# Maxima subtracted by matrix products and exponentials over whole banks in a chain of six attentions

## Chip, cores and metric

One Trainium2 chip, all 8 cores, one launch. Each core takes two of the 16 batches and reads all the weights. The metric is device microseconds of the slowest core. Each engine is named by its short name: PE (TensorE), ACT (ScalarE), DVE (VectorE), POOL (GpSimd), SP (the DMA queue used here).

## The reference

For each of 16 batches, x is 128 tokens x 256 features, float32, and so is the context. Eight layers follow one another: cross-attention 0 (RMS norms, batch mask), attention 1 (weight mask: exponentials are multiplied by it, and 1e-9 is added to their sum), attention 2 (self, quantised), attention 3 (cross, quantised), a gated feed-forward, attention 4 (cross), attention 5 (self, pair mask), a feed-forward of 1024 hidden features. All attentions have 16 heads of 16 features:

```python
scores = q @ k^T * 16**-0.5 (+ mask)
p      = exp(scores - max(scores)) / sum(exp(scores - max(scores)))
out    = (p @ v) @ Wo + bo + x
# attentions 2 and 3 only: q, k, v, p go through fake quantisation, p as
# clip(round(p / dw), 0, 255) * dw with dw = 1/255
```

## The kernel before

**Tiling.** The two batches (0 and 1) of a core are two chains of the same stages, interleaved. All of x is [128 tokens, 256] and stays in SBUF. The eight PSUM banks are four per batch. The 16 heads are dealt into four chunks of four heads; the scores of a chunk fill one bank (128 queries x 4 heads x 128 keys). Two chunks make a half, which is 128 rows of the turned output. Features are stored so that a strip of 32 rows (two heads of 16, one of them masked to zero in the keys) serves one chunk: `score` (L723) issues for each half kt of the features four matmuls, one per strip and bank, which run side by side in the rows of PE's array. A float32 matmul appears in the trace as two records, a transpose as one.

**Order.** Each engine runs its own in-order stream. All streams are cut from one list, `SCHEDULE` (L224 to L284), that a planner wrote out: an entry is batch, stage and number, as `0exp2`. Each engine's section walks the list and issues its own part of the stage (`steps`). So the list fixes the order in every queue; semaphores fix the data. The weights come through SP's queue in the order of their use, once, ahead of the work.

**One float attention, per batch.** `queries`, `score`, then per chunk c: `max` (DVE, L1159, the negated maximum of four heads out of PSUM), `clamp` (DVE, L1167, only with a mask), `exp` (ACT, L926, four instructions of one head each, because each head has its own bias, the negated maximum), `flip` (PE, L739, four transposes of the probabilities back into the bank), `first` (ACT, L941, the bank to SBUF as probT; in attention 1 `evac` L1211 on DVE, which multiplies by the transposed mask), `values` (PE, L752). `total` (DVE, L1221) sums the exponentials of a chunk. Per half follow `denom` and `inv_denom` (DVE), `spread` (POOL, L1364), `spin` (PE, L772), `spin_keep` (ACT, L947) and `settle` (DVE, L1249): the inverse sums are widened to 128 columns, transposed and multiplied into the output. Attention 1 gets its sums from a column of ones in the values; its output is copied (`lift`), transposed back (`back`), multiplied (`share`) and transposed again (`attend`, `att_keep`). Masks enter as a bf16 product with the identity under the scores (`mask`, L695).

**One quantised attention, per batch.** `exp` also gives the sum of each head (`accum_out`, L935). `invert` and `scale` (DVE) make one factor a head; chunks 0, 1 and 2 are multiplied on POOL (`weigh`, L1357), chunk 3 on DVE (`press`, L1192). `round` (DVE, L1202) rounds by adding and subtracting 1.5 x 2^23 into bf16. `flip` transposes bf16, `evac` (DVE, L1211) clips at 255, `values` follows.

**Fillers.** `rest` and `churn` (L845, L856) are products of ones into a bank that nobody reads, 8 and 6 of them.

**Feed-forward.** `gate`, `up`, `gelu` (ACT, another table than the exponential), `mix` (DVE), `down`.

Of the kernel before, what the change touches and what calls it, by code (L numbers as in the profile page):

```python
# [13 lines left out]
P = 128  # L14
BATCHES, S, D, H = 16, 128, 256, 16
B = BATCHES // CORES
DH = D // H
KT = D // P
NC = 4
# [12 lines left out]
SUMS = DH  # L32
WEIGHED = (0, 1, 2)
# [33 lines left out]
class Attention:  # L67


    def __init__(self, index, weights, kv, pre_g, pre_b, bq=None, bk=None, bv=None, bias=None,  # L70
# [11 lines left out]
        self.guard = {"batch": (1e-30, ALU.max), "weights": (1e-9, ALU.add)}.get(mask)  # L82

        self.weighted = mask == "weights"
        self.summed = not self.quantised and not self.weighted

    def taken_by_act(self, c):
        return self.summed
# [64 lines left out]
def softmax_and_values(p):  # L153

    if p.quantised:
        return ("score0 score1 max0 clamp0 exp0 max1 clamp1 exp1 invert0 scale0 weigh0 max2 clamp2 exp2 invert1 scale1 weigh1 "
                "round0 flip0 max3 clamp3 exp3 evac0 invert2 scale2 weigh2 round1 flip1 values0 evac1 invert3 press3 round2 flip2 "
                "values1 evac2 round3 flip3 values2 evac3 values3").split()
    stages = ("mask1 mask3 mask0 mask2 score0 score1 max0 clamp0 exp0 max1 clamp1 exp1 flip0 max2 clamp2 evac0 exp2 "
              "flip1 max3 clamp3 values0 evac1 exp3 flip2 values1 evac2 flip3 values2 evac3 values3").split()  # L160
    left_out = {None: ["mask0", "mask1", "mask2", "mask3", "clamp0", "clamp1", "clamp2", "clamp3"], "batch": ["mask1", "mask2", "mask3"]}.get(p.mask, [])
    stages = [stage for stage in stages if stage not in left_out]
    if p.summed:
        stages = [stage.replace("evac", "first") for stage in stages]
        for c in range(NC):
            stages.insert(stages.index("exp%d" % c) + 1, "total%d" % c)
    return stages


def round_of_statistics(kind, rms):  # L170
# [4 lines left out]
NUMBERED = ["mask", "score", "max", "clamp", "exp", "invert", "scale", "weigh", "press", "round", "flip", "first", "evac", "values", "q", "q_keep", "q_widen", "k_keep", "gate",  # L175
            "denom", "inv_denom", "lift", "back", "share", "total", "spread", "spin", "spin_keep", "settle", "up", "gelu", "mix", "down"]
# [7 lines left out]
def settling(p):  # L184

    guard = ["denom"] if p.guard else []
    if p.summed:
        return [step + half for half in "01" for step in guard + ["inv_denom", "spread", "spin", "spin_keep", "settle"]]
# [1240 lines left out]
```

## Time and profile before

| | us |
|---|---|
| median of 3 runs | 188.83 |
| lowest, highest | 186.29, 189.26 |
| span of the profiled execution, slowest core (core 1) | 184.4 |
| spans of the 8 cores | 181.0 to 184.4 |
| busy: PE, DVE, ACT, POOL | 157.9, 135.1, 116.8, 39.9 |

The span runs from the first to the last instruction of a core. The time of a run also holds what lies around it; the median of the runs is 4.4 us above this span. The time of the profiled execution itself is not listed apart from its span.

### The profile page before, as it was taken

How to read it: one execution, taken by the hardware profiler on the slowest of the kernel's cores; microseconds unless marked ns; L12 is line 12 of the kernel's file. 1: busy time of each engine (PE TensorE's matmuls, PEld its weight loads, DVE VectorE, ACT ScalarE, POOL GpSimd, SP SyncE). 2: the span in 40 equal slices, each digit the busy share in tenths (PEclk: the TensorE clock that was granted, in tenths of full speed). 3: DMA queues.
4: the chain of work that ended last, by engine and by line, in shares of the span. 5: the costliest groups of instructions: out<-in, count | busy, mean ns of one | idle time of the engine just before them, and what ended most of it. 6: DMA issues, size and time to landing. Idle time of an engine off the chain costs nothing.

```text
span 184.4 us, 3784 instructions; the slowest of 8 cores (181.0 to 184.4 us)
## 1 busy us (share of the span) xinstructions
PE 157.9 (86%) x1319; PEld 116.9 (63%) x1319; DVE 135.1 (73%) x428; ACT 116.8 (63%) x394; POOL 39.9 (22%) x66
## 2 busy tenths in 40 slices
PE   1599999999978736968877998999997999899994
PEld 1185676765636612754546995899665667569893
DVE  5368999689977969789797777664839669993300
ACT  0505898259713899956945991279569429996340
POOL 6211002130023143521602441110141220110400
PEclk9969999999999995597899999999999999999999
DMA  5849651619962429300000000000000000000000
GB/s 103 206 97 302 225 194 48 198 51 293 316 256 79 166 68 338 109 0 4 0 0 2 5 0 0 0 4 2 0 4 0 0 0 5 0 4 0 0 28 28
DMA packets 7306, 14.44 MB, mean 78 GB/s; under 512 B 1016, under 2 KB 5624, under 8 KB 6904
## 3 DMA queue, kind: packets, MB, share of 16 engines
q1 hardware_dynamic: 6704, 13.85, 24.2%
q10 hardware_dynamic: 584, 0.36, 0.9%
q8 instruction: 10, 0.16, 0.3%
q14 instruction: 8, 0.07, 0.1%
HBM read 13.95 MB, written 0.26 MB: 77 GB/s over the span
## 4 chain that ended last, share of the span: by engine, by line
PE 53%; ACT 24%; DVE 15%; issue 3%; DMA 2%; POOL 2%; DVEq 0%
ACT prob L938 9%; PE ps L631 8%; PE ps L818 8%; ACT prob L935 8%; PE ps L801 6%; PE ps L670 5%; PE ps L749 5%; PE ps L734 4%; PE ps L833 4%; PE ps L768 4%; PE ps L684 2%; DVE neg_max_raw L1165 2%; DMA ident<-in_ident 2%; DVE probT L1216 2%; POOL rstd L1340 2%
## 5 line engine op out<-in xcount | busy, mean ns | idle before, releaser
L938 ACT ACTIVATE prob<-ps,neg_max 128x128 f32<-128x128 f32 x128 | 35.0, 412 | 2.5 <-DVE neg_max L1176 1.3
L935 ACT ACTIVATE prob<-ps,neg_max,d_score 128x128 f32<-128x128 f32 x64 | 28.4, 485 | 5.8 <-DVE neg_max L1174 5.7
L1165 DVE TENSOR_REDUCE neg_max_raw<-ps 128x4 f32<-128x512 f32 x40 | 26.3, 680 | 2.1 <-PE ps L734 1.7
L818 PE MATMUL ps<-hT,w 128*128 128x128 f32 x192 | 22.5, 276 | 0.5 <-ACT hT L911 0.5
L818 PEld LDWEIGHTS ps<-hT,w 128*128 128x128 f32 x192 | 22.0, 192 | 1.2 <-ACT hT L911 1.1
L1340 POOL TENSOR_TENSOR rstd<-moments,power 128x1 f32<-128x1 f32 x14 | 7.8, 558 | 59.0 <-DVE moments L1073 59.0
L749 PE MATMUL ps<-ident,prob 128*128 128x128 f32 x128 | 19.1, 281 | 1.3 <-ACT prob L938 1.1
L631 PE MATMUL ps<-hT,weights 128*128 128x128 f32 x128 | 18.3, 289 | 1.4 <-DVE hT L1148 0.9
L631 PEld LDWEIGHTS ps<-hT,weights 128*128 128x128 f32 x128 | 16.3, 197 | 4.1 <-DVE hT L1148 1.6
L749 PEld LDWEIGHTS ps<-ident,prob 128*128 128x128 f32 x128 | 14.0, 141 | 5.6 <-ACT prob L938 3.6
L1361 POOL TENSOR_TENSOR prob<-prob,prob_scale 128x512 f32<-128x512 f32 x12 | 12.6, 1047 | 20.6 <-DVE prob_scale L1189 20.6
L911 ACT ACTIVATE hT<-ps,fvec 128x128 f32<-128x128 f32 x14 | 6.4, 459 | 15.0 <-PE ps L684 15.0
L801 PE MATMUL ps<-weights,attT 128*128 128x256 f32 x48 | 14.8, 437 | 1.0 <-DVE attT L1254 0.7
L1225 DVE TENSOR_REDUCE sums<-prob 128x4 f32<-128x512 f32 x24 | 15.5, 670 | 0.1
L935 ACT ACTIVATION_READ_ACCUMULATOR prob<-ps,neg_max,d_score 128x1 f32 x64 | 14.8, 231 | 0.0
L945 ACT ACTIVATE probT<-ps 128x512 f32<-128x512 f32 x24 | 13.9, 682 | 1.4 <-PE ps L749 1.3
L833 PE MATMUL ps<-w,prob 128*128 128x256 f32 x64 | 14.7, 380 | 0.0
L833 PEld LDWEIGHTS ps<-w,prob 128*128 128x128 f32 x64 | 11.8, 190 | 1.4
L976 ACT ACTIVATE prob<-ps,fvec 128x128 f32<-128x128 f32 x32 | 8.9, 376 | 5.5 <-PE ps L818 5.4
L801 PEld LDWEIGHTS ps<-weights,attT 128*128 128x128 f32 x48 | 9.3, 213 | 4.5 <-DVE attT L1254 1.6
L1355 POOL TENSOR_TENSOR x<-x,rvec 128x256 f32<-128x256 f32 x14 | 10.1, 725 | 9.5 <-PE ps L684 9.5
L734 PE MATMUL ps<-k_heads,qT 32*128 32x256 f32 x128 | 10.1, 406 | 0.0
(134 smaller groups left out, 274.2 us busy)
## 6 DMA issues: line engine op xcount, KB each, us to landing
weights<-in_attention_weights SPq DMA_DIRECT2D x5, 768.0 KB, 9.0
w<-in_L_xattn_ff_w SPq DMA_DIRECT2D x1, 2048.0 KB, 12.4
w<-in_L_xattn_w SPq DMA_DIRECT2D x2, 1024.0 KB, 11.0
rvec<-in_row_constants SPq DMA_DIRECT2D x1, 1664.0 KB, 10.3
weights<-in_attention_weights SPq DMA_DIRECT2D x48, 32.0 KB
w<-in_L_xattn_ff_w SPq DMA_DIRECT2D x1, 1024.0 KB, 17.1
weights<-in_attention_weights SPq DMA_DIRECT2D x2, 256.0 KB, 7.5
prob<-in_ctx SPq DMA_DIRECT2D x2, 128.0 KB, 5.3
```

The source lines that it names most:

```text
L631: last = pe.matmul(dst(mt), weights[:, a.index, which, kt, mt * P:(mt + 1) * P], src[:, kt, :], start=(kt == 0), stop=(kt == KT - 1))
L734: last = pe.matmul(bank(b, r)[:, kt * HC * S:(kt + 1) * HC * S], q[strip, kt, :], k_heads_of(a, b)[strip, kt, :, :], start=(a.mask is None ...
L749: last = pe.transpose(dst[:, j, :], src[:, c * CH + j, :], one[:, :])
L801: last = pe.matmul(y_out(b), attT[b][:, kt, :], weights[:, a.index, 3, kt, :], start=(kt == 0), stop=(kt == KT - 1))
L818: last = pe.matmul(dst[:, j * S:(j + 1) * S], w1[f.index][:, kt, c0:c0 + P], hT[b][:, kt, :], start=(kt == 0), stop=(kt == KT - 1))
L833: last = pe.matmul(down_out(f, b), hidden[b][:, m, :], w2[f.index][:, m, :], start=(m == 0), stop=(m == MT - 1))
L935: last = act.activation(prob[b][:, h, :], src, ACT.Exp, bias=bias, scale=d_score[:, i:i + 1], accum_out=sums[b][:, h:h + 1])
L938: last = act.activation(prob[b][:, h, :], src, ACT.Exp, bias=bias)
L945: act.activation(probT[b][:, heads_slice(c), :], heads_of(chunk_bank(b, c)), ACT.Identity).then_inc(probT_by_act[b], 1)
L1165: dve.tensor_reduce(dst[b][:, hs], heads_of(chunk_bank(b, c)), AX_X, ALU.max, negate=True).then_inc(done[b], 1)
L1225: dve.tensor_reduce(sums[b][:, heads_slice(c)], prob[b][:, heads_slice(c), :], AX_X, ALU.add).then_inc(totalled[b], 1)
L1361: pool.tensor_tensor(prob[b][:, hs, :], prob[b][:, hs, :], prob_scale[b][:, hs].unsqueeze(2).broadcast_to([P, CH, S]), ALU.mult).then_inc( ...
```

## The change

It changes the softmax of all six attentions, the fillers and the whole list.

- The scores are formed twice. The first time (`score`) only the maxima are read from them. DVE writes the negated maximum of a half as two bf16 parts (`high`, `low`, the second being the rest of the first) into a [128, 128] tile, PE transposes it (`tip`), ACT copies 64 rows of it (`tip_keep`). `lay` then forms the scores anew over the same banks: in each bank a one-hot product puts the negated maxima down, and the scores are added to them in PSUM. In the float attentions `lay` has the keys as the stationary operand, so that the result is already keys x queries and needs no transpose; it uses 16 one-hot and 16 score matmuls of 128 columns per batch. The masks of attentions 1 and 5 are laid again, transposed. Attention 0 gets its mask as a bias of the exponential.
- `exp` is one instruction per bank (128 x 512), without a bias by head and without a sum. In the float attentions it writes probT. `flip`, `first`, `total` and the chain from `denom` to `spin_keep` go. The sums are products with a matrix of ones beside the values (`values`), their inverses are taken over [128 x 128] per half out of PSUM (`sums_invert`), after a copy by ACT that adds the guard where there is one (`sums_keep`). In attention 1 `ease` (DVE) multiplies the exponentials in SBUF by the mask.
- Quantised: `total` on DVE for all four chunks; `weigh` multiplies and adds 1.5 x 2^23 in one step, four instructions of a head each, on ACT for chunks 0, 2, 3 and on POOL for chunk 1. `round` and `press` go; `flip` transposes float32, and `evac` subtracts 1.5 x 2^23 and clips.
- The fillers `churn` go, `rest` are 10. The Gelus of both batches of the first feed-forward now stand between the last exponential of attention 3 and the first of attention 4; before, exponentials of the other batch lay between them. `clear` on POOL stands later.

The core of the diff:

```diff
+WEIGHED_BY = ("act", "pool", "act", "act")
+TOTALLED_BY = ("dve", "dve", "dve", "dve")
...
+            def tip(t, half, b):
+                a = PASSES[t]
+                pe.wait_ge(nm_low[b], HALVES * a.index + half + 1)
+                pe.transpose(nm_out(b, half), nm_wide[b][:, half, :], ident_b[:, :]).then_inc(nm_tp[b], 1)
...
+            def lay(t, half, b):
+                a = PASSES[t]
+                chunks = range(half * NC // HALVES, (half + 1) * NC // HALVES)
+                pe.wait_ge(nm_kept[b], HALVES * a.index + half + 1)
...
+                if a.quantised:
+                    for r in chunks:
+                        strip = slice(r * STRIP, (r + 1) * STRIP)
+                        pe.matmul(chunk_bank(b, r), nm_rows[b][strip, :], one_hot[strip, :, :].rearrange("p j s -> p (j s)"),
+                                  start=True, stop=False, skip_group_check=True)
...
+                    return
+                if a.mask in ("weights", "pairs"):
...
+                    for r in chunks:
+                        pe.matmul(chunk_bank(b, r), ident_b[:, :], bias[:, :].unsqueeze(1).broadcast_to([P, CH, S]),
+                                  start=True, stop=False, skip_group_check=True)
+                for j in range(CH):
+                    for r in chunks:
+                        strip = slice(r * STRIP, (r + 1) * STRIP)
+                        pe.matmul(chunk_bank(b, r)[:, j * S:(j + 1) * S], one_hot[strip, j, :], nm_rows[b][strip, :],
...
+                for kt in range(KT):
+                    for m in range(HC):
+                        for r in chunks:
+                            strip = slice(r * STRIP, (r + 1) * STRIP)
+                            j = kt * HC + m
+                            last = pe.matmul(chunk_bank(b, r)[:, j * S:(j + 1) * S], k_heads_of(a, b)[strip, kt, m, :], qT[b][strip, kt, :],
+                                             start=False, stop=True, skip_group_check=True)
...
+            def values(t, c, b):
...
+                if not a.quantised:
+                    for j in range(CH):
+                        last = pe.matmul(sums_out(b, half)[j * STRIP:(j + 1) * STRIP, :], ones_pairs[:, m, :],
+                                         source[:, c * CH + j, :], start=False, stop=(m == HC - 1), skip_group_check=True)
...
             def score(t, c, b):
...
-                for j in range(CH):
-                    h = c * CH + j
-                    src, bias = chunk_bank(b, c)[:, j * S:(j + 1) * S], neg_max[b][:, h:h + 1]
...
+                act.wait_ge(laid[b], NC * a.index + c + 1)
+                src = heads_of(chunk_bank(b, c))
+                if a.quantised:
+                    i = QUANTISED.index(a.index)
+                    last = act.activation(prob[b][:, heads_slice(c), :], src, ACT.Exp, scale=d_score[:, i:i + 1])
...
+            def weigh(t, c, b):
...
+                    for h in range(c * CH, (c + 1) * CH):
+                        last = act.activation(prob[b][:, h, :], prob[b][:, h, :], ACT.Identity, scale=prob_scale[b][:, h:h + 1], bias=magic[:, 0:1])
...
+            def keep_tip(t, half, b):
...
+                act.activation(nm_rows[b][half_rows(half), :], nm_out(b, half)[half_rows(half), :], ACT.Identity).then_inc(nm_kept[b], 1)
...
+            def high(t, half, b):
...
+                dve.tensor_scalar(dst, src, MAX_FLOOR, None, ALU.min).then_inc(nm_high[b], 1)
...
+            def low(t, half, b):
...
+                dve.scalar_tensor_tensor(out=dst, in0=src, scalar=MAX_FLOOR, in1=parts(half, b, 0)[0], op0=ALU.min, op1=ALU.subtract).then_inc(nm_low[b], 1)
...
             def evac(t, c, b):
...
+                dve.tensor_scalar(probT_q[b][:, hs, :], heads_of(chunk_bank(b, c)), MAGIC, 255.0, ALU.subtract, ALU.min).then_inc(probT_ready[b], 1)
...
+            def invert_sums(t, half, b):
...
+                dve.reciprocal(row_inv[b][:, half, :], src).then_inc(row_inverted[b], 1)
```

The stages of a float attention in their new order, and of a quantised one (each chain by itself; the list interleaves the two batches):

```
float:     score0 score1 max0 max1 high0 low0 tip0 max2 tip_keep0 max3 lay0 exp0 high1 low1 tip1 tip_keep1
           exp1 lay1 exp2 exp3 values0 values1 values2 values3
quantised: score0 score1 max0 max1 high0 low0 tip0 tip_keep0 lay0 max2 max3 exp0 total0 exp1 high1 low1 tip1 tip_keep1
           lay1 invert0 scale0 weigh0 total1 invert1 scale1 weigh1 flip0 exp2 evac0 values0 total2 ...
```

## Rows read from the trace of the kernel before

**Rows 1.** The page: span, PE and ACT shares, and the chain by engine.

```profile
span 184.4 us, 3784 instructions; the slowest of 8 cores (181.0 to 184.4 us)
...
PE 157.9 (86%) x1319; PEld 116.9 (63%) x1319; DVE 135.1 (73%) x428; ACT 116.8 (63%) x394; POOL 39.9 (22%) x66
...
PE 53%; ACT 24%; DVE 15%; issue 3%; DMA 2%; POOL 2%; DVEq 0%
```

**Rows 2.** Busy us of each engine by stage, with granted clock and DMA share.

```profile
core 1: us, PE busy (x) PEld busy (x) DVE busy (x) ACT busy (x) POOL busy (x), PEclk, DMA share, GB/s
15.00:56.00 41.00, 38.40 (x366) 25.71 (x366) 36.06 (x111) 26.82 (x93) 5.32 (x11) 1.00 0.62 202
56.00:134.00 78.00, 64.89 (x511) 50.57 (x511) 61.18 (x192) 55.16 (x195) 21.62 (x28) 0.91 0.14 45
62.00:74.00 12.00, 6.92 (x58) 3.78 (x57) 10.21 (x37) 11.98 (x52) 3.86 (x4) 0.77 0.54 174
134.00:169.00 35.00, 32.88 (x323) 23.07 (x323) 26.28 (x70) 26.88 (x84) 6.37 (x14) 1.00 0.01 2
```

**Rows 3.** Chain that ended last, in order: start us, us, what.

```profile
22.00 0.86 PE ps L734 x16
...
24.75 0.62 PE ps L768 x16
...
28.33 1.78 PE ps L749 x16
...
62.38 1.82 ACT prob L935 x8
...
74.29 2.01 PE ps L670 x4
...
87.36 1.95 PE ps L801 x4
...
104.78 1.28 ACT L976
...
142.85 0.66 PE ps L749 x4
...
147.05 1.03 PE ps L801 x4
...
148.97 0.86 PE ps L717 x4
```

**Rows 4.** Timeline of ACT in the last float attention: start us, us.

```profile
159.47 1.11 ACT L945 ACTIVATE probT<-ps 128x512 f32<-128x512 f32 x2
...
160.58 3.26 ACT L938 ACTIVATE prob<-ps,neg_max 128x128 f32<-128x128 f32 x12
```

**Rows 5.** VectorE groups by form: busy us, mean ns of one, idle before.

```profile
L1165 DVE TENSOR_REDUCE neg_max_raw<-ps 128x4 f32<-128x512 f32 x40 | 26.3, 680 | 2.1 <-PE ps L734 1.7
...
L1225 DVE TENSOR_REDUCE sums<-prob 128x4 f32<-128x512 f32 x24 | 15.5, 670 | 0.1
...
L1209 DVE TENSOR_SCALAR probT<-prob 128x512 bf16<-128x512 f32 x16 | 7.2, 458 | 1.4 <-POOL prob L1361 1.3
...
L1216 DVE TENSOR_SCALAR probT<-ps 128x512 bf16<-128x512 bf16 x16 | 6.2, 408 | 0.0
...
L1218 DVE TENSOR_TENSOR probT<-ps,mask_weightT 128x512 f32<-128x512 f32 x8 | 5.3, 684 | 0.4 <-PE ps L749 0.4
...
L1176 DVE TENSOR_SCALAR neg_max<-neg_max_raw 128x4 f32<-128x4 f32 x24 | 3.7, 159 | 0.0
...
L1174 DVE TENSOR_SCALAR neg_max<-neg_max_raw,d_score 128x4 f32<-128x4 f32 x16 | 3.5, 217 | 0.1
...
L1198 DVE SCALAR_TENSOR_TENSOR prob<-prob,d_weigh,inv_sum 128x512 f32<-128x512 f32 x4 | 3.0, 745 | 0.0
...
L1182 DVE RECIPROCAL inv_sum<-sums 128x4 f32<-128x4 f32 x16 | 2.6, 170 | 3.0 <-ACT prob L935 2.7
...
L1247 DVE RECIPROCAL inv_denom<-sums 128x8 f32<-128x8 f32 x8 | 1.5, 192 | 0.1
```

More of the change, by code:

```diff
@@ L80, in __init__ @@
         self.quantised = delta is not None
[L82 to L88, printed above, removed]
+        self.guard = {"batch": 1e-30, "weights": 1e-9}.get(mask)
 class FeedForward:
@@ L161, in softmax_and_values @@
[L161 to L167, printed above, removed]
+        return ("score0 score1 max0 max1 high0 low0 tip0 tip_keep0 lay0 max2 max3 exp0 total0 exp1 high1 low1 tip1 tip_keep1 lay1 invert0 scale0 weigh0 "
+                "total1 invert1 scale1 weigh1 flip0 exp2 evac0 values0 total2 invert2 scale2 weigh2 exp3 flip1 evac1 values1 total3 invert3 scale3 "
+                "weigh3 flip2 evac2 values2 flip3 evac3 values3").split()
@@ L170, in round_of_statistics @@
 def round_of_statistics(kind, rms):
     return [step + kind for step in ["stats_", "aggr_"] + (["square_"] if rms else []) + ["power_"]]
-NUMBERED = ["mask", "score", "max", "clamp", "exp", "invert", "scale", "weigh", "press", "round", "flip", "first", "evac", "values", "q", "q_keep", "q_widen", "k_keep", "gate",
-            "denom", "inv_denom", "lift", "back", "share", "total", "spread", "spin", "spin_keep", "settle", "up", "gelu", "mix", "down"]
+NUMBERED = ["mask", "score", "max", "high", "low", "exp", "total", "invert", "scale", "weigh", "flip", "evac", "values", "q", "q_keep", "q_widen", "k_keep", "gate",
+            "tip", "tip_keep", "lay", "ease", "sums_keep", "sums_invert", "settle", "up", "gelu", "mix", "down"]
@@ L184, in settling @@
 def settling(p):
-    guard = ["denom"] if p.guard else []
-    if p.summed:
-        return [step + half for half in "01" for step in guard + ["inv_denom", "spread", "spin", "spin_keep", "settle"]]
-    return [step + half for half in "01" for step in ["lift", "back"] + guard + ["inv_denom", "share"]] + ["attend", "att_keep"]
+    return [step + half for half in "01" for step in (["sums_keep"] if p.guard else []) + ["sums_invert", "settle"]]
 def stages_of(t):
@@ L324, in q_products, with earlier_chunks @@
     return KT * a.index + mt + 1
-def taken_before(a, c, by_act):
-    return sum(other.taken_by_act(n) == by_act for other in ATTENTIONS[:a.index + 1] for n in range(NC if other is not a else c))
+def earlier_chunks(table, a, c, engine):
+    return QUANTISED.index(a.index) * table.count(engine) + table[:c].count(engine)
 def round_before(t):
```

483 lines of the change are left out of this document (238 added, 245 removed).

## The prediction

> **What bounds the kernel now.** I read the page first, then the stages, then the chain, then single groups. The page gives a span of 184.4 us on the slowest core, TensorE (PE) busy for 86% of it, VectorE (DVE) for 73%, ScalarE (ACT) for 63%; the chain that ended last runs 53% on PE and 24% on ACT [rows 1]. The runs of the kernel are 188.8 us in the median, so 4.4 us lie around this span; I add that to every sum.
>
> The windows cut the span by what runs: attentions 0 and 1 (15 to 56 us), the two quantised attentions and the gated feed-forward (56 to 134), attentions 4 and 5 (134 to 169). In the first and the last, PE is busy 38.4 of 41 and 32.9 of 35 us, with ACT and DVE behind it. In the middle nothing is full over the whole stretch (PE 64.9, DVE 61.2, ACT 55.2 of 78), but from 62 to 74 us ACT is busy 11.98 of 12 us while the PE clock falls to 0.77 of full in the mean [rows 2]. PE's busy time is not all work: four transposes alone take 0.66 us on the chain, sixteen together 1.78, so 0.44 for four; about 0.22 us of each separately awaited group is its tail [rows 3].
>
> **ACT, part by part.** Exponentials without a sum run at 3.26/12 = 0.27 us a head, a bank moved whole at 1.11/2 = 0.56 us [rows 4]; with the running sum, four heads take 1.82 us [rows 3]. An exponential over a whole bank isn't in the trace: I take the 0.56 of the move (ends 0.5 and the 1.08 of four heads). The summed float chunks (24: attentions 0, 4, 5, two batches, four chunks) fall from 1.08 + 0.56 to 0.56: -26 us. Attention 1's eight save 0.52 each: -4. The 16 quantised ones save 1.26 each: -20. Added: the weighing of three chunks in four on ACT, 12 x 4 x 0.27 = +13 us, and 24 copies of the transposed maxima, each priced as one head, some 0.3, so +7. The new order puts both batches' Gelus side by side, so one exchange of tables (1.28 us there and as much back, one row of the two shown [rows 3]) is gone: -2.6. ACT loses about 33 us in all, but in the quantised stage only 20 - 13 - 2.4 + 2.6, about 7.
>
> **DVE.** Quantised: 16 totals at 0.67 (+10.7); the move of the transposed bank reads f32 in place of bf16, 0.68 in place of 0.41 by the row of the masked move (+4.4); high and low parts, 16 at 0.2 by the clamps' rows (+3.2); a fourth scale per attention (+0.9); away are the rounding 7.2, the press 3.0 and the clamp 3.5: net +5.5 us [rows 5]. Float: totals -15.5, clamps -3.7, small inverses and guards -4, high and low +6.4. Attention 1's multiplication by the mask moves from the transposed bank to SBUF at the same price (5.3). The inverses are what no row shows: 16 of 128x128 out of PSUM. Small ones cost 170 ns for 4 columns and 192 for 8 [rows 5], 5.5 ns a column, which gives 0.85 us for 128; a plain pass of that width would be 0.3 (684 ns for four times as many columns). I take 0.85, being the reciprocal's own rows: +13.6, and +4.8 as the other end. DVE ends about 2 us above its 135 in all. The inverse of the last half stands between the last value product and the projection, 0.85 us per attention and batch. What it replaces there (spread, transpose, copy) was of the same length, so I charge nothing for it.
>
> The Trainium skill, "VectorE: DVE Perf Modes", section "First, the fixed hardware budget", says that a reciprocal is an iterated divide with a repeat count of 8. The slope of the two rows, 5.5 ns, is well above one element per cycle of its 0.96 GHz and below eight. By the page 128 columns would be about 1.2 us (an estimate), and the 16 would cost 6 us more than in my sum.
>
> **PE.** Per attention and batch. Scores formed again: the first pass does four strips of 256 columns at once, sixteen records in 0.86 us, 0.43 a set; the second pass has 128 columns and two strips a set, eight sets of 0.215 = 1.72. One-hot products in bf16: 512 columns take 0.86/4 = 0.215 [rows 3], so eight sets of 128 take 0.43. Sums by a ones matrix: as the value products, sixteen records (eight products) in 0.62, sixteen products 1.25. Two bf16 transposes of the maxima 0.22. Away: sixteen transposes 1.78, two of the inverse 0.22. Net +1.6 us; attention 5 lays its mask a second time, +0.86; attention 1 loses six transposes (0.67) in place of two and gains the mask: +2.0. For both batches: +3.2, +4.1, +3.2, +5.0 for attentions 0, 1, 4, 5. Quantised, each: one-hot 0.43, scores 0.43, transposes 0.22, flips in f32 in place of bf16 +0.9: +2.0, so +8 for four, less six filler products on the warmed array (-1.5). PE gains some +22 us of pure work. If two strips don't run side by side, the laying doubles: +17 more. If they do so faster than this there is no row for it; the lower end is that the tails vanish.
>
> **What lies on the path.** From 15 to 56 us PE gets +7.3 against 2.6 us of idle time. In return a float attention no longer alternates transposes and values, so per attention and batch four groups with their 0.22 us tails go, 3.5 us in all, and ACT is never late. I charge +3. From 134 to 169 us: +8.2, less 3.5, less half of the 2.1 idle: +3.5. From 56 to 134 us DVE gets +5.5 and PE +6.5; ACT loses 4.8 and its full stretch. I charge +1.5 and take back 1.3 for one of the table loads on the chain. Sum +6.7: span 191.1, time **195.5 us**.
>
> New waits: the transposition of the maxima waits for DVE's low part, the laying for ACT's copy. PE is in order, so behind each stand the other batch's products, and behind ACT's copy its exponentials. The chain first score, two maxima (2 x 0.68), high, low (0.4), transposition and copy (0.6), laying (some 1.1 for a half), exponential takes about 4.1 us up to the first exponential where it took 0.84; four exponentials and moves of 6.6 us per batch shrink to 2.2. The two about cancel while the other batch's work covers them. POOL's clear moves behind the powers of x, before the first values are needed; POOL's spreads and two thirds of its weighing go, one chunk as four small instructions instead of one (1 to 2 us, in the shade of the other chunks). SP's queue keeps its order. The start gets some 1 us of small constants, hidden behind the loads.
>
> **Rivals.**
> A faster kernel (0.25): ACT was the true bound. 24% of the chain, 44 us, is ACT [rows 1], and from 62 to 74 us it is full. Where its exponentials shrink, PE's waits and tails shrink too, and a denser PE stays at its full clock: two products of 256 columns took 1.95 and 2.01 us there, 1.03 at full clock; with the two other such pieces of the chain some 3.7 us were lost so [rows 3]. Then the outer stages come out at -1 each, the middle at -3.7 - 1.3: about -7, **182 us**. Against it stands PE's 38.4 of 41 us.
> No change (0.22): the tails and the clock give back what PE's work costs; 189 us.
> Slower still (0.13): entering and leaving the row strips costs what a separate group does. The laying in two halves adds four such changes per attention and batch, 48 x 0.22 = 10.6 us, of which half is on the path; and the long inverses show, half of 0.55 x 16: **204 us**. It decides if a laying isn't followed at once by products of the same kind. The Trainium skill, "TensorEngine Tiling (Array Packing)", section "Key Properties", says that changing the tiling mode drains the engine; the 0.66 beside 0.44 us agrees with a drain, but doesn't part it from a plain tail.
> That the change doesn't do what it says: if the planner's order leaves PE waiting for the maxima of one batch while the other has nothing ready, PE idles in the outer stages; I count it in the slower share.
>
> **Numbers.** Forecast 195.5 with 0.40, its own range 191 to 200. The slower case at 204 has 0.13, no change 0.22, faster 0.25. The range for 8 in 10 is 182 to 205: from the faster case to the slower one. A change of 2% is about what a measurement of this kernel can tell; so faster by over 2% 0.25, within 2% 0.23 (the no-change case and the forecast's lowest edge), slower by over 2% 0.52.
>
> **What would show it.** Right: ACT busy near 84 us, PE near 175 and its share of the chain above 60%; in the outer stages no ACT share worth naming; the inverses near 0.85 us; the second scores at 0.2 us a pair of strips. Wrong: inverses at 0.3; laying of a half far from 1.1 us; PE busy no higher than 158 though it does more, which would mean that its present busy time was tails; the quantised stage under 74 us; or the clock of that stage at 1.00, which alone is worth 3.7 us.

## The result, and where the time went

The changed kernel takes 202.24 us in the median against 188.19 for the kernel before on the same chip: ratio 1.0772, 95% interval 1.0726 to 1.0818, slower. (Some runs fall into a slower state, with one die's cores at a lower clock, as one of these four with 224.2 us did; the ratios leave them out.) The forecast was 195.5 with a range of 182 to 205, so the time lies inside, but outside the forecast's own 191 to 200, and nearer to the rival "slower still" (204). In the profiled executions the span goes from 184.4 to 199.8 us, 15.4 more; the prediction's sum had 6.7.

The page after, with the lines that answer to [rows 1]:

```profile
PE 172.9 (87%) x1894; PEld 136.0 (68%) x1894; DVE 142.3 (71%) x416; ACT 91.0 (46%) x222; POOL 29.9 (15%) x58
...
PE 66%; DVE 15%; ACT 10%; DMA 4%; issue 3%; SPq 1%; DVEq 0%
```

ScalarE (ACT) lost 26 us of work and 14 points of the chain, and TensorE (PE) took both over. To see where the time came from, both spans are cut at the same event: the end of the second batch's residual sum behind each pass (L1300 and L1336; L1277 and L1313 before). The last feed-forward, behind the last cut, took as long in both and isn't shown. The pieces are: up to attention 0, attention 1, the two quantised attentions with the gated feed-forward ("quantised stretch"), attention 4, attention 5. First the kernel before in this cut, which [rows 2] doesn't have:

```profile
core 1: us, PE busy (x) PEld busy (x) DVE busy (x) ACT busy (x) POOL busy (x), PEclk, DMA share, GB/s
0.00:34.50 34.50, 27.62 (x227) 19.49 (x228) 26.13 (x106) 18.11 (x58) 6.90 (x17) 0.95 0.62 174
34.50:55.90 21.40, 19.68 (x185) 12.19 (x185) 18.33 (x55) 12.21 (x44) 3.05 (x5) 1.00 0.65 214
55.90:131.80 75.90, 63.21 (x493) 49.69 (x491) 60.03 (x188) 54.12 (x194) 20.78 (x25) 0.91 0.14 47
131.80:148.50 16.70, 15.05 (x150) 10.35 (x149) 11.25 (x30) 10.85 (x32) 4.26 (x9) 1.00 0.00 1
148.50:169.70 21.20, 20.31 (x199) 14.34 (x198) 16.63 (x47) 17.66 (x55) 2.95 (x7) 1.00 0.01 2
```

and the changed kernel in the same cut:

```profile
core 6: us, PE busy (x) PEld busy (x) DVE busy (x) ACT busy (x) POOL busy (x), PEclk, DMA share, GB/s
0.00:38.50 38.50, 30.98 (x370) 23.63 (x371) 28.14 (x106) 12.50 (x31) 6.37 (x14) 0.96 0.60 167
38.50:64.30 25.80, 21.13 (x304) 14.37 (x302) 21.10 (x50) 8.51 (x22) 2.68 (x4) 1.00 0.65 206
64.30:139.90 75.60, 66.15 (x514) 54.25 (x515) 59.66 (x179) 46.70 (x117) 14.54 (x30) 0.91 0.10 32
139.90:160.60 20.70, 18.11 (x295) 14.29 (x294) 15.25 (x36) 9.10 (x19) 2.55 (x4) 1.00 0.01 2
160.60:185.10 24.50, 24.50 (x340) 18.70 (x339) 15.87 (x40) 10.35 (x23) 2.51 (x4) 1.00 0.01 3
```

The reader is to see that the quantised stretch takes as long (75.9 and 75.6 us), and that each of the four pieces with a float attention is 3.3 to 4.4 us longer: +4.0, +4.4, +4.0, +3.3. They aren't longer for one reason. In attention 5 PE is busy all 24.50 us, 4.2 more than before. In attention 1 it has only 1.45 us more to do and stands idle for 4.7 us where it stood idle for 1.7.

The cut is at the same event, but at one place not at the same work. These are the exponentials of the float attentions (L938 before, L973 after; each x counts a table load as well where there is one) in the quantised stretch and in attention 4, first before, then after:

```profile
core 1: us, ACT busy (x), PEclk, DMA share, GB/s
55.90:131.80 75.90, 5.62 (x17) 0.91 0.14 47
131.80:148.50 16.70, 4.44 (x16) 1.00 0.00 1
```

```profile
64.30:139.90 75.60, 0.00 (x0) 0.91 0.10 32
139.90:160.60 20.70, 5.74 (x9) 1.00 0.01 2
```

In the kernel before, half of attention 4's 32 exponentials ran ahead of the cut, beside the second batch's gated feed-forward, and with them four of its eight maxima (L1165) and four of its eight totals (L1225, 2.54 us). In the new order none do. So the quantised stretch takes as long with less in it, and part of attention 4's +4.0 is work that stood elsewhere. Only the two together can be compared: 92.6 us before, 96.3 after.

The chain of waits of attention 4 shows PE waiting for VectorE (start us, us, what):

```profile
149.46 0.26 PE ps L827 x8
...
149.75 0.96 DVE row_inv L1286
...
150.85 0.29 DVE attT L1275
151.13 0.88 DVE row_inv L1286
...
152.10 0.30 DVE attT L1275
...
152.45 1.13 PE ps L836 x4
```

Behind the sums of the first half (L827) stand two inverses and two multiplications, one half after the other, before the projection (L836) may start: 2.7 us. The second half's sums are formed meanwhile. Eight of the 16 inverses are on the chain. From the last product of a batch to its projection the timelines show, for the second batch of attention 4, before (value product L768, projection L801) and after (sum L827, projection L836):

```profile
145.50 0.43 PE L768 MATMUL ps<-probT,v_summed 128*32 128x128 f32 x8
146.95 1.13 PE L801 MATMUL ps<-weights,attT 128*128 128x256 f32 x4
```

```profile
156.93 0.40 PE L827 MATMUL ps<-probT,ones_pairs 128*32 128x128 f32 x8
159.01 1.13 PE L836 MATMUL ps<-weights,attT 128*128 128x256 f32 x4
```

That is 1.02 us before and 1.68 after; for the first batch it is 0.72 and 1.60. In attention 5 the chain shows PE's own work, the laying of one half, one-hot products (L789) and second scores (L796), with the mask (L784):

```profile
170.76 0.54 PE ps L784 x2
171.29 0.33 PE ps L789 x8
171.62 0.95 PE ps L796 x16
```

A half costs 0.33 + 0.95 = 1.28 us where the prediction's prices give 1.08, and its mask 0.54 in place of 0.43 (0.53 or 0.54 in all eight cases, from start to start).

The groups that answer to [rows 4, 5], VectorE (DVE) and ACT (busy us, mean ns of one):

```profile
L1286 DVE RECIPROCAL row_inv<-ps 128x128 f32<-128x128 f32 x8 | 7.6, 954 | 0.9 <-PE ps L827 0.8
...
L982 ACT ACTIVATE prob<-prob,magic,prob_scale 128x128 f32<-128x128 f32 x48 | 19.3, 492 | 2.5 <-DVE prob_scale L1252 2.5
L973 ACT ACTIVATE probT<-ps 128x512 f32<-128x512 f32 x24 | 13.3, 595 | 14.3 <-PE ps L796 14.2
L969 ACT ACTIVATE prob<-ps,d_score 128x512 f32<-128x512 f32 x16 | 10.3, 684 | 1.9 <-PE ps L774 1.9
```

L973 waits 14.2 us for the second scores: in the float attentions ACT now waits for PE, as was meant.

### The profile page after: what moved, and what is told of

It reads as the page before. It is cut to its first block, busy times and chain, and to the rows that moved or that the text cites. A ratio compares the mean times of both kernels' runs of the same rounds, so it can differ in the third digit from the quotient of the medians.

```text
span 199.8 us, 4748 instructions; the slowest of 8 cores (197.8 to 199.8 us)
## 1 busy us (share of the span) xinstructions
PE 172.9 (87%) x1894; PEld 136.0 (68%) x1894; DVE 142.3 (71%) x416; ACT 91.0 (46%) x222; POOL 29.9 (15%) x58
## 4 chain that ended last, share of the span: by engine, by line
PE 66%; DVE 15%; ACT 10%; DMA 4%; issue 3%; SPq 1%; DVEq 0%
PE ps L853 11%; PE ps L642 8%; PE ps L868 7%; PE ps L796 6%; PE ps L836 6%; PE ps L742 5%; ACT prob L982 4%; DMA prob<-in_ctx 4%; PE ps L678 4%; DVE row_inv L1286 4%; PE ps L823 3%; PE ps L807 3%; ACT prob L969 3%; DVE neg_max_raw L1204 2%; PE ps L789 2%
## 5 line engine op out<-in xcount | busy, mean ns | idle before, releaser
L1204 DVE TENSOR_REDUCE neg_max_raw<-ps 128x4 f32<-128x512 f32 x48 | 31.2, 680 | 8.1 <-PE ps L742 7.9
L853 PE MATMUL ps<-hT,w 128*128 128x128 f32 x192 | 22.8, 275 | 0.0
L853 PEld LDWEIGHTS ps<-hT,w 128*128 128x128 f32 x192 | 22.4, 192 | 0.5 <-ACT hT L947 0.2
L982 ACT ACTIVATE prob<-prob,magic,prob_scale 128x128 f32<-128x128 f32 x48 | 19.3, 492 | 2.5 <-DVE prob_scale L1252 2.5
L642 PE MATMUL ps<-hT,weights 128*128 128x128 f32 x128 | 18.4, 289 | 1.8 <-DVE hT L1188 1.1
L973 ACT ACTIVATE probT<-ps 128x512 f32<-128x512 f32 x24 | 13.3, 595 | 14.3 <-PE ps L796 14.2
L642 PEld LDWEIGHTS ps<-hT,weights 128*128 128x128 f32 x128 | 16.8, 200 | 3.9 <-DVE hT L1188 2.1
L796 PE MATMUL ps<-qT,k_heads 32*128 32x128 f32 x256 | 17.4, 277 | 0.0
L836 PE MATMUL ps<-weights,attT 128*128 128x256 f32 x48 | 13.2, 397 | 2.6 <-DVE attT L1275 2.5
L796 PEld LDWEIGHTS ps<-qT,k_heads 32*128 32x128 f32 x256 | 15.3, 187 | 0.0
L868 PE MATMUL ps<-w,prob 128*128 128x256 f32 x64 | 14.8, 379 | 0.0
L823 PE MATMUL ps<-probT,v_summed 128*32 128x128 f32 x256 | 13.2, 279 | 0.4 <-DVE probT L1237 0.4
L807 PE MATMUL ps<-ident,prob 128*128 128x128 f32 x64 | 12.0, 345 | 1.7 <-ACT prob L982 1.5
L827 PE MATMUL ps<-probT,ones_pairs 128*32 128x128 f32 x256 | 12.9, 273 | 0.0
L1268 DVE TENSOR_SCALAR probT<-ps 128x512 bf16<-128x512 f32 x16 | 10.7, 684 | 3.0 <-PE ps L807 2.9
L868 PEld LDWEIGHTS ps<-w,prob 128*128 128x128 f32 x64 | 11.7, 190 | 1.3
L807 PEld LDWEIGHTS ps<-ident,prob 128*128 128x128 f32 x64 | 9.5, 178 | 3.8 <-ACT prob L982 3.2
L836 PEld LDWEIGHTS ps<-weights,attT 128*128 128x128 f32 x48 | 8.3, 190 | 4.7 <-DVE attT L1275 3.4
## 6 DMA issues: line engine op xcount, KB each, us to landing
w<-in_L_xattn_w SPq DMA_DIRECT2D x2, 1024.0 KB, 10.4
w<-in_L_xattn_ff_w SPq DMA_DIRECT2D x1, 1024.0 KB, 15.4
```

Source lines behind the costliest of these rows:

```text
L642: last = pe.matmul(dst(mt), weights[:, a.index, which, kt, mt * P:(mt + 1) * P], src[:, kt, :], start=(kt == 0), stop=(kt == KT - 1))
L796: last = pe.matmul(chunk_bank(b, r)[:, j * S:(j + 1) * S], k_heads_of(a, b)[strip, kt, m, :], qT[b][strip, kt, :], start=False, stop=True, ...
L807: last = pe.transpose(heads_of(chunk_bank(b, c))[:, j, :], prob[b][:, c * CH + j, :], ident[:, :])
L823: last = pe.matmul(attT_out(a, b, half)[j * STRIP:(j + 1) * STRIP, :], v_pairs_of(a, b)[:, half, j, m * STRIP:(m + 1) * STRIP], source[:, ...
L827: last = pe.matmul(sums_out(b, half)[j * STRIP:(j + 1) * STRIP, :], ones_pairs[:, m, :], source[:, c * CH + j, :], start=False, stop=(m == ...
L836: last = pe.matmul(y_out(b), attT[b][:, kt, :], weights[:, a.index, 3, kt, :], start=(kt == 0), stop=(kt == KT - 1))
```

## The experiments

Each is an edit of the changed kernel, but for the three that say otherwise. The times of pieces are those of the cut above, on the profiled execution's slowest core; where the cores differ, the median of the same piece over the eight cores is given too. For the changed kernel these medians are 37.0, 25.8, 75.4, 20.7 and 24.5 us, and the span 198.7.

**The clears.** In the order both clears of the value buffers are moved from behind the powers of x to the front:

```
-... 0power_xof0 0restof0 0clearof0 0normof0 ... 1ctx_turnof0 1clearof0
+1clearof0 0clearof0 ... 0power_xof0 0restof0 0normof0 ... 1ctx_turnof0
```

> Only the order on GpSimd is changed: both clears of the value buffers stand at the start again, as in the kernel before. In the changed kernel's trace two VectorE passes that overlap these clears took 1.47 us where the same passes took 0.33 to 0.35 before, and the first scores start 2.8 us later (17.26 against 14.44 us). Theory A (the clears stretch passes that the start waits for): both passes back at 0.35 us, first scores some 2 us earlier, time 202.2 - 2 = some 200 us, ratio to the kernel before 1.066. Theory B (what the prediction said: hidden behind the loads, the start is late for the added constants): the passes get short, the first scores move under 0.5 us, ratio stays at 1.077.

Ratio 1.0761 (1.0677 to 1.0845). The timeline of the changed kernel shows what the clears did (start us, us):

```profile
5.75 0.53 POOL L1410 MEMSET v_summed<- 128x512 f32 x1
5.84 1.48 DVE L1175 TENSOR_SCALAR z<-x,rstd 128x256 f32<-128x256 f32 x1 [0.82 <-POOL rstd L1369]
...
6.22 0.95 POOL L1411 MEMSET v_pairs<- 128x1024 bf16 x1
```

The VectorE pass lasts 1.48 us and ends at 7.32, right behind GpSimd's clear at 7.17. With the clears in front the same pass takes 0.35:

```profile
5.97 0.35 DVE L1175 TENSOR_SCALAR z<-x,rstd 128x256 f32<-128x256 f32 x1 [0.83 <-POOL rstd L1369]
```

Attention 0 ends at 35.9 us in place of 38.5 (37.4 on the changed kernel's core 0, whose clock was full there); over the eight cores the median goes from 37.0 to 35.8, so 1.2 us won. On the slowest core that is lost again, as the quantised stretch takes 77.5 us at a clock of 0.87:

```profile
61.70:139.20 77.50, 68.29 (x515) 55.41 (x515) 59.69 (x179) 46.77 (x116) 14.53 (x30) 0.87 0.11 33
```

That core is the worst of the eight: the medians are 26.5 us in attention 1 (0.7 more) and 75.8 in the quantised stretch (0.4 more), and 197.9 for the span (0.8 less). Theory A was right on the start. On the time the ratio sides with B, but its interval is 0.017 wide and nearly reaches A's 1.066, so a gain near 1 us is neither shown nor excluded by it.

**The inverses.**

```
-dve.reciprocal(row_inv[b][:, half, :], src)
+dve.tensor_copy(row_inv[b][:, half, :], src)
```

> The sixteen reciprocals of 128x128 are replaced by copies of the same tiles (the division by the sums is left out). A copy of that size takes 0.29 us by the changed kernel's rows, a reciprocal 0.95, so DVE gives back 10.6 us in all. Theory A (the chain holds 7.2 us of reciprocals, eight of the sixteen, so they are on the path): time falls by 8 x 0.66 = 5.3 us at most, 4 to 5 expected, to 197.5, ratio 1.052, most of it in attentions 1 and 4, where PE idles. Theory B (the prediction: what they replace was as long, nothing to charge; TensorE's work is the path): under 1 us, ratio 1.073 or more.

Ratio 1.062 (1.054 to 1.07): 199.7 us, about 2.5 less than the changed kernel, between the two theories. The pieces say where (attention 1, attention 4):

```profile
37.20:61.40 24.20, 21.07 (x304) 14.19 (x302) 18.50 (x50) 8.45 (x21) 2.68 (x4) 1.00 0.67 217
137.10:157.00 19.90, 17.61 (x296) 14.13 (x295) 12.88 (x37) 9.07 (x19) 2.54 (x4) 1.00 0.01 2
```

1.6 us in attention 1, 0.8 in attention 4, none in attention 5 (24.50 again), and none up to attention 0 by the medians (37.1): the inverses cost where PE has nothing beside them.

**The sums by a ones matrix.** The second loop of the value products is left out; the inverse reads a tile of ones.

```
-for j in range(CH):
-    last = pe.matmul(sums_out(b, half)..., ones_pairs[:, m, :], source[:, c * CH + j, :], ...)
+# none
-dve.reciprocal(row_inv[b][:, half, :], src)
+dve.reciprocal(row_inv[b][:, half, :], ones_wide[:, :])
```

> The products with the ones matrix are left out of the four float attentions (no sums; the reciprocals stay, over a tile of ones). In attention 5 these products take 2.25 us of TensorE for both batches by their starts, 9 us in all four. Theory A (TensorE is the path in attentions 0 and 5, VectorE's inverses in 1 and 4): -2.25 each in 0 and 5, about half in 1 and 4, together -6 to -7, time 196, ratio 1.043. Theory B (mode changes and tails, not columns, are what TensorE waits out): the groups of values stay as many, so -3 at most, ratio 1.06.

Ratio 1.0798 (1.0702 to 1.0894): nothing won. Its profiled execution ran with a low clock in attention 1 (0.76), so only attentions 4 and 5 are read, both at full clock:

```profile
144.40:164.50 20.10, 16.75 (x231) 12.40 (x230) 15.01 (x36) 9.07 (x19) 2.54 (x4) 1.00 0.01 2
164.50:188.20 23.70, 23.28 (x276) 16.85 (x276) 15.70 (x41) 10.35 (x23) 2.51 (x4) 1.00 0.01 2
```

0.6 and 0.8 us less, for sums that fill some 2.25 us by their starts. Part of the rest is PE's wait for the next exponential, which the sums had filled: without them an exponential of 0.59 us stands on the chain of attention 5 ahead of a value group, for either batch. Part is the end of each group of value products, beside which the sums had started. Both theories priced them too high.

**Scores formed once.** In the float attentions the first scores, maxima and parts go, and the exponential takes a tenth of the scores:

```
+ORDER = [... if not float or stage not in ("mask", "score", "max", "high", "low", "tip", "tip_keep")]
-    pe.matmul(..., one_hot[strip, j, :], nm_rows[b][strip, :], start=..., stop=False)
-last = act.activation(probT..., src, ACT.Exp)
+last = act.activation(probT..., src, ACT.Exp, scale=0.1)
```

> In the four float attentions the first scores, their masks, the maxima and their two bf16 parts are left out; only the transposed scores are formed, in the same two halves, and the exponential takes a tenth of them so that it stays finite. TensorE loses by the starts of the trace some 4 to 5.3 us per attention for both batches, 19 in all, VectorE 22 us of maxima and 5 of parts. Theory A (the second forming of the scores is what made the kernel slower; TensorE bounds the outer stages): -15 to -17 us, time 186, ratio 0.99. Theory B (the inverses on VectorE are the bound once PE has slack): -8, ratio 1.035.

Ratio 1.0261 (1.0192 to 1.0329), 192.3 us: 10 less, not 15 to 17. The run leaves out the maxima as well, 22 us of VectorE that the kernel before has too, so not all of the 10 us belongs to the second forming. Attentions 4 and 5:

```profile
135.10:154.80 19.70, 17.14 (x227) 14.08 (x226) 9.33 (x20) 7.96 (x15) 2.55 (x4) 0.83 0.01 2
154.80:175.50 20.70, 19.62 (x264) 15.75 (x264) 9.90 (x25) 9.15 (x19) 2.51 (x4) 1.00 0.01 2
```

Attention 5 gives back 3.8 us, attention 4 only 1.0, at a clock of 0.83. The cores part the two: on core 3 the clock was full there and attention 4 took 18.1 us, on the seven others it was 0.83 and it took 19.8 to 20.1. So the low clock hid some 1.7 to 2 us.

**Fillers.** Products on a warmed tile where PE stands idle, 8, 6, 4, 4 and 2 of them, each as

```
-1outof1
+1churn3of1 (x8) 1outof1
```

> The changed kernel with 24 filler products (bf16, 512 columns, 0.215 us each) into banks that are free, where TensorE stands idle: 8 before the last projection of attention 1, 10 and 6 in the two quantised attentions. In the changed kernel's trace the granted clock is 0.5 from 65 to 68, 78 to 85 and 102 to 106 us, each time right behind an idle stretch of TensorE of 1 to 2.8 us. Theory A (the idle time lets the clock fall, and the low clock is on the path): the clock of the stretch from attention 1's end to the gated feed-forward's end rises from 0.91 to 0.97 or more and it gets 3 to 6 us shorter, time some 198, ratio 1.055. Theory B (the clock falls anyway, or TensorE isn't the bound there): clock up or not, time within 1 us of 202, ratio 1.07 to 1.08.

Ratio 1.0708 (1.0616 to 1.0799), 200.3 us. The quantised stretch of the slowest core, then of core 0:

```profile
63.40:138.50 75.10, 66.99 (x530) 52.25 (x531) 59.09 (x179) 46.87 (x116) 14.47 (x30) 0.98 0.11 32
```

```profile
62.90:136.80 73.90, 65.11 (x528) 50.98 (x531) 59.42 (x180) 46.70 (x116) 14.53 (x30) 1.00 0.11 35
```

The slowest core is the only one of the eight whose clock still fell there, once, for 3.4 us. On the seven others it stayed full and the stretch took 73.9 or 74.0 us, where the changed kernel's median was 75.4 at 0.93. So 1.5 us came of theory A's 3 to 6, and 2.2 us in the median span (198.7 to 196.5); the ratio lies in theory B's range, but the time, 2 us lower, doesn't. The low clock cost that stretch some 1.5 us. Together with the clears:

> The changed kernel with both clears at the start (as clears_first) and the 24 filler products (as fillers). clears_first brought the end of attention 0 forward by 1.5 to 2.6 us, and then took 77.5 us for the quantised stretch at a mean clock of 0.87 where the changed kernel took 75.6 at 0.91; fillers held the clock at 0.98 there and took 75.1. Theory A (the gain of the start was lost to the clock): with the clock held the two add up, quantised stretch 74 to 75.5 us, time 198, ratio 1.055 to 1.06. Theory B (the start's gain is taken in by the waits behind it whatever the clock): time as fillers, 200, ratio 1.068 or more.

Ratio 1.0586 (1.0547 to 1.0625), 198.15 us, as theory A had it. The median span is 195.3 us: 3.4 less than the changed kernel's, where the clears alone gave 0.8 and the fillers alone 2.2. So the two add up, and at most some tenths of a us more; that the start's gain stays only where the clock stays isn't shown. The last of this line puts clears, fillers and 5 more fillers (ahead of the second batch's turn of attention 4) into float_no_maxima:

> float_no_maxima (no first scores, no maxima and no parts in the float attentions, a tenth of the scores in the exponential) with the clears at the start, the 24 fillers, and 5 more ahead of the second batch's turn of attention 4, where TensorE stood idle for 1.4 us and the clock then was 0.5 for 7 us. It asks how much of the second forming of the scores was hidden by the low clock in that run (attention 4's stretch took 20.1 us at 0.83 there, 20.7 at 1.00 in the changed kernel). Theory A (the forming costs in attention 4 what it costs in 5, 3.8 us, and the clock hid it): attention 4's stretch 17 to 18 us, time 187.5, ratio 1.00. Theory B (attention 4 runs by the chain of exponential, values, sums, reciprocal and projection, whatever TensorE has to do): that stretch 19 us or more at a clock of 0.95 or more, time 189.5 or more, ratio 1.01 or more.

Ratio 1.0125 (1.0039 to 1.0211), 189.6 us. Attention 4:

```profile
134.80:152.90 18.10, 15.29 (x231) 11.70 (x232) 9.27 (x21) 7.90 (x15) 2.54 (x4) 1.00 0.01 2
```

18.1 us at full clock, 2.6 less than in the changed kernel; theory A's 17 to 18 for the piece is missed by 0.1, and core 3 of the run before had shown the same 18.1. In attention 5 it is 3.8. On the chain of attention 4 stands here the exchange of ScalarE's tables (1.28 us), which in the changed kernel ran beside PE's products (at 144.81, off the chain); that is as long as the difference, a likely cause that no run tests. The time is theory B's, which on this core has to do with a low clock up to attention 0 (0.87); the other seven have spans of 182.2 to 184.2 us, the kernel before 181.0 to 184.4 [rows 1]. By the medians of the cores it is 182.9 us against 183.2. With the scores formed once, no maxima and the clock held the changed kernel comes near the one before, and isn't ahead of it.

**Who bounds the quantised stretch.** Work is moved onto VectorE in one run, off it in the other:

```
-WEIGHED_BY = ("act", "pool", "act", "act")
+WEIGHED_BY = ("dve", "pool", "dve", "act")
```

> Chunks 0 and 2 of each quantised attention are weighed by VectorE in place of ScalarE (four 128x128 instructions each). ScalarE's weighing of a chunk takes 1.53 to 1.66 us on the changed kernel's chain (0.38 us an instruction), VectorE's isn't in any trace: a pass of twice the columns takes 0.35, so 0.2 each, 0.8 a chunk. Theory A (ScalarE's weighing is late in the quantised stretch, TensorE waits for it): 8 chunks x 0.7 us, half of it on the path, -2 to -3 us, ratio 1.063. Theory B (VectorE, 79% busy in that stretch, is the bound there): +1 to +3 us, ratio 1.085.

Ratio 1.1139 (1.1052 to 1.1227). In the other, chunks 1 and 3:

```
+if TOTALLED_BY[c] == "act":
+    for h in ...: act.activation(prob[b][:, h, :], src[:, h - c * CH, :], ACT.Exp, ..., accum_out=sums[b][:, h:h + 1])
```

> In chunks 1 and 3 of the quantised attentions the exponential goes head by head with a running sum again (ScalarE, four of 0.45 us in place of one of 0.68), and VectorE's totals of these chunks go. VectorE -8 x 0.68 = -5.4 us, ScalarE +8 x 1.14 = +9.1. Theory A (VectorE is what the quantised stretch runs by; moving 6 us onto it made that stretch 5.9 us longer): the stretch from attention 1's end to the feed-forward's end falls from 75.6 to 71 to 73, time 199, ratio 1.06. Theory B (what made it longer was only that the weighing itself came later, a matter of the chain from exponential to transposition, not of VectorE's load): each head's exponential with sum makes the chain 0.4 us longer per chunk, stretch 76 to 79, ratio 1.08 to 1.09.

Ratio 1.1075 (1.098 to 1.117). The quantised stretch of the first, then of the second:

```profile
63.80:145.30 81.50, 68.85 (x515) 56.09 (x515) 65.61 (x212) 34.95 (x84) 14.88 (x30) 0.88 0.10 31
```

```profile
63.60:144.80 81.20, 67.52 (x514) 55.82 (x515) 55.75 (x171) 52.87 (x172) 14.54 (x30) 0.87 0.10 30
```

The first adds 6 us to VectorE and the stretch grows by 5.9; the second takes 3.9 off VectorE and adds 6.2 to ACT, and it grows by 5.6. VectorE as the bound explains the first and forbids the second, ACT as the bound the other way round. So it is neither's total. Exponential, total, inverse, scale, weighing and transposition are one chain through both engines, and each serves two batches in a fixed order, so added work on either can delay the other batch's links as well; that last step is argued. In the second run weighing and head-wise exponentials are 17.0% and 10.4% of that stretch's chain. The low clock takes part too: it is 0.88 and 0.87 in the two runs, and holding it from 0.93 to full was worth 1.5 us. And PE stays a bound beside them: in the changed kernel its four longest groups (L853, L868, L807, L642) alone make 44.6% of that stretch's chain. How much of the 5.6 and 5.9 us an order made for the new division would save was not tried.

**The quantised part alone.** The kernel before, with only its quantised attentions in the new form and their stretch of the order; in the second run the second batch's later steps stand 25 places earlier.

> The kernel before, with the two quantised attentions alone as in the change (maxima in two parts, scores formed twice, one exponential per bank, totals on VectorE, weighing by table, their stretch of the order); the four float attentions and their order as before. Theory A (the whole loss lies in the start and the float attentions; by the sums of both traces the stretch from the end of attention 1 to the end of the gated feed-forward took 75.9 us before and 75.6 after): time as before, ratio 1.00, between 0.99 and 1.01, that stretch 74 to 77 us. Theory B (the change costs everywhere, and the quantised part only looks even because the late start lets it catch up): that stretch 78 us or more, ratio 1.02.

> As quantised_alone (only the two quantised attentions in the changed form), with the seam of the two orders mended: there the second batch came out of the feed-forward early, the first batch's attention 4 had no partner (24.0 us for the stretch of attention 4 against 16.7 before, TensorE busy 18.2 of them, clock 0.86), while the quantised stretch itself took 76.2 us against 75.9. Here the second batch's steps from attention 4 on stand 25 places earlier. Theory A (the quantised part costs nothing by itself): attention 4's stretch back at 17 to 19 us, time within 2 us of before, ratio 1.00 to 1.015. Theory B (the quantised part's order leaves the batches so that time is lost behind it whatever stands there): stretch of attention 4 at 21 us or more, ratio 1.03 or more.

Ratios 1.0492 (1.042 to 1.0565) and 1.1281 (1.1143 to 1.1419). The first run, quantised stretch and attention 4:

```profile
57.20:133.40 76.20, 66.22 (x533) 53.34 (x532) 59.54 (x180) 48.84 (x119) 13.80 (x29) 0.93 0.15 46
133.40:157.40 24.00, 18.20 (x158) 12.89 (x155) 16.13 (x39) 15.15 (x48) 4.32 (x9) 0.86 0.00 1
```

The stretch takes 76.2 against 75.9 us, and attention 4, which has the old form, 24.0 in place of 16.7. But all 32 exponentials of attention 4 (L929) now stand behind the cut, where the kernel before had 16:

```profile
133.40:157.40 24.00, 8.69 (x32) 0.86 0.00 1
```

So the stretch is as long as before with half of a batch's attention 4 taken out of it, and that half is part of the 7.3 us in attention 4; the two pieces together went from 92.6 to 100.2 us. My mended seam made it worse (attention 5 and the last feed-forward took 28.3 and 20.0 us). Neither theory is shown: what the quantised form costs by itself, and what the orders do, which no longer let attention 4 begin beside the feed-forward, these runs don't part. An order that does was not tried.

**Only the rounding the new way**, in the kernel before: the weighing adds the rounding constant, the transposes go in f32.

```
-pool.tensor_tensor(prob[b][:, hs, :], ..., prob_scale..., ALU.mult)
+for h in ...: pool.tensor_scalar(prob[b][:, h, :], ..., prob_scale[b][:, h:h + 1], MAGIC, ALU.mult, ALU.add)
```

> The kernel before, float part and scores untouched; in its quantised attentions only the rounding is done the changed kernel's way: the weighing adds the rounding constant (GpSimd for chunks 0 to 2 in four instructions, VectorE for chunk 3), the transposes go in f32 and the move takes the constant off. VectorE loses 7.2 us of rounding, and gains 4.4 for the f32 move; TensorE gains 3.6 us of f32 transposes; GpSimd's weighing of a chunk goes from 1.05 us to four of 0.38. Theory A (VectorE's load bounds that stretch): -1 to -3 us, ratio 0.985 to 0.995, a version ahead of both. Theory B (TensorE and the chain count as much): +1 to +4 us, ratio 1.005 to 1.02.

Ratio 1.02 (1.0032 to 1.0367): theory B. VectorE has less to do there (59.05 us against 60.03), but GpSimd's weighing of a chunk takes 4 x 0.37 = 1.5 us in place of 1.05, and the move of the transposed bank, now f32, has 9.2% of that stretch's chain where it had 3.9%:

```profile
56.40:135.60 79.20, 64.13 (x491) 51.56 (x489) 59.05 (x187) 54.13 (x193) 25.01 (x61) 0.96 0.15 45
```

Here the order hardly changed, and the stretch grew by 3.3 us (by the medians from 75.0 to 79.4): so the new rounding, on these engines, isn't free.

No version beats the kernel before. The best of the changed kernel is clears_and_fillers, 198.15 us.

## Why the prediction was right or wrong

The direction and the wide range were right. The sum was not: +15.4 us of span against +6.7, and 5.4 of the 8.7 missing lie up to the end of attention 1.

- **"I charge +3" from 15 to 56 us**: the step that failed most, +8.4 up to the end of attention 1. Known parts are the clears (1.2 us by clears_first), the inverses (1.6) and the second scores with the maxima (attention 1 took 21.3 us in place of 25.8 in no_maxima_clock_kept, as long as before). They overlap, so they don't add up to the 8.4.
- **"What it replaces there (spread, transpose, copy) was of the same length, so I charge nothing for it"**: wrong. In attention 4 the way from the last product to the projection is 1.60 and 1.68 us where it was 0.72 and 1.02, and with the inverses copied 2.5 us came off (1.6 in attention 1, 0.8 in attention 4). The price itself, 0.85, was near: 0.95 measured. By the Trainium skill, "VectorE: DVE Perf Modes", section "First, the fixed hardware budget", the estimate had been 1.2; the runs lie nearer to the rows' slope than to that, and a plain pass of this width (0.28, L1275) is a third of it.
- **"The two about cancel while the other batch's work covers them"**: in attention 1 nothing covers them. PE's idle time went from 1.7 to 4.7 us there, behind maxima, the multiplication by the mask and the inverses, all on VectorE (21.1 of 25.8 us busy).
- **The start**: "POOL's clear moves behind the powers of x, before the first values are needed" and "some 1 us of small constants, hidden". The values weren't the issue: the clears held up VectorE's norms beside them.
- **Attentions 4 and 5, "+8.2, less 3.5, less half of the 2.1 idle: +3.5"**: they got 7.3 us longer. PE's busy time rose by 3.06 + 4.19 = 7.25, and its idle time over the two stayed as it was, 2.5 and 2.6 us, so the half of it that was taken back wasn't there. Two terms are missing in the sum. I forgot the tails on what came: a half's laying at 1.28 in place of 1.08 is 0.4 us per batch and attention, and the second mask at 0.54 a half in place of 0.43 is 0.2 more per batch in attention 5, together 2.0. And the new order moved 16 score records and 6 transposes of attention 4 into this window, 1.5 us by my own prices. With both, 8.2 comes to 11.7, of which 7.25 showed: the tails that I took off (3.5) were there, if anything too few.
- **The quantised stretch**: +1.5 - 1.3 was charged, -0.3 came, by luck. DVE's +5.5 didn't show (60.03 to 59.66 us) because four maxima and four totals of attention 4, some 5 us, had left the stretch with the order. (My charge there also took ACT's copies off twice, 4.8 for "about 7".) What that stretch costs with the same work in it stays open.
- **PE and its share**: 172.9 us busy and 66% of the chain, near 175 and above 60%, as said.
- **ACT**: 91.0 us, not 84. The weighing was priced at 0.27 a head by [rows 4]; twelve of them take 4.60 us on the chain, 0.38 each, 5 us in all. [Rows 4] had one tile as operand beside the input, the weighing has two, scale and bias. The Trainium skill, "ScalarE: Activation LUTs", section "What ACT_TABLE_LOAD costs", gives 186 ns and 0.833 per column, 93 more for each such operand, and 93 of overlap: an estimate of 0.39 for this one, which the trace bears out. The quantised exponential, with the scale as its tile, takes 0.68 and not 0.56. One exchange of tables went, as said: six loads before, four after.
- **The rival "slower still"** came nearest in time (204) with half of its mechanism: the long inverses cost 2.5 us, not 4.4, and a half's laying is 0.2 us longer than its prices, where the rival's two changes of the strip groups would make it 0.44. It was no better an account than mine.
- **"A faster kernel"** rested on ACT as the bound and on PE's clock in the quantised stretch. ACT lost 26 us and nothing came of it. Fillers held the clock at full on seven cores and gained 1.5 us, not 3.7.

## What to carry to other kernels

Price the tails and mode changes of what an edit adds like those of what it removes. Charge anything that stands between the last product and a projection in full, unless the trace shows another batch's work beside it. When two kernels with different orders are cut at the same event, count the instructions on both sides before calling a piece even: here 16 exponentials had changed sides. And read a gain on all cores: on the slowest core alone the held clock seemed worth 0.5 us, on the others it was 1.5.

No run gave the changed kernel's work a different full order, or the kernel before a new one, so what the new list costs by itself isn't known.

## What the runs showed of the hardware

- A VectorE pass of 128x256 from SBUF lasted 1.48 us beside GpSimd clears, 0.35 without, and ended as the clears ended. The Trainium skill, "SBUF — State Buffer", section "Who interferes with whom", says that such a pass and GpSimd share one pair of ports, which the one that issues first holds to its end; the trace agrees in that the pass stood still, though it also gave way to the second clear, which began 0.38 us after it.
- The granted clock fell to 0.5, the lower of the two levels (1.2 GHz), from 65 to 68, 78 to 85 and 102 to 106 us on the changed kernel's slowest core, each time after PE had stood idle for 1 to 2.8 us in all; in `fillers` it stayed full in that stretch on seven cores and fell once, for 3.4 us, on the slowest.
- What the low clock costs in time: 1.5 us of 75.4 in the quantised stretch (0.93 against full), and 1.7 to 2 us of 20 in attention 4 of float_no_maxima (0.83 on seven cores, full on one).
- The sums by a ones matrix cost 0.6 and 0.8 us in attentions 4 and 5 where they take 2.25 by their starts.
